# Batch 0's opening stages in halves of the tokens, with GpSimd taking part of the normalizing, and batch 1's scan at eight chosen steps

### What does this kernel compute?

```python
xn = _ln(x, g_ssm, b_ssm)
A_cont = -jnp.exp(log_A)
dt = jax.nn.softplus(jnp.einsum('bsrc,c->bsr', xn, w_dt) + b_dt)
log_a = dt * A_cont
cs = jnp.cumsum(log_a, axis=1)
log_M = cs[:, :, None, :] - cs[:, None, :, :]
M = jnp.where(tmask[None, :, :, None], jnp.exp(log_M), 0.0)
ssm_out = jnp.einsum('btjr,bjrc->btrc', M, xn) + x      # a scan over the tokens
fn = _ln(ssm_out, g_ffn, b_ffn).reshape(b, s, d * d)
h = jax.nn.gelu(fn @ W1 + bb1, approximate=False)
y = (h @ W2 + bb2).reshape(b, s, d, d)
return ssm_out + y
```

### What was edited?

- The tokens of batch 0 go in two halves of 512. The first norm's statistics are combined for tokens 0 to 511 and then for the rest; the step-size chain (abs, exp, ln, exp) works on 64 partitions x 512 elements per half, where the upper 32 rows hold a second copy from which the low part of the decay is made; the broadcast of the decay is one matmul with 64 rows for each half tile instead of four with 32 rows. The scan of half 1 starts from the last column of half 0.
- Each scanned half tile is transposed back and added at once; the second norm's statistics come from bn_stats on VectorE, where ScalarE squared before.
- The copies of transposed tokens out of PSUM are on ScalarE; the affine step after the first norm is on VectorE for half 0 and on ScalarE for half 1. GpSimd normalizes tiles 4 to 7 of batch 0, all of batch 1, and tiles 0 to 3 for the second norm, and does four quarter-width affine steps.
- The loop's first two products wait for half of `fn` only. The rest of half 1 (three scans, five sums, the second norm, four normalizations, transposes, copies, the affine step and half of batch 1's step-size sums) is issued inside steps 0 to 3, the rest of batch 1's decay in steps 4 to 7.
- Batch 1's scan has its feature tiles at steps 11, 19, 24, 36, 39, 47, 52 and 64; load, broadcast, scan, transposes and sum take the steps from one before to two behind. The load of `bb` moves behind the scan.

```diff
-SCAN_AT, SCAN_STEP = 10, 7
+SCAN_STEPS = (11, 19, 24, 36, 39, 47, 52, 64)
@@ readiness of fn
-                eng.wait_ge(fn_rdy, T * (b + 1))
+                eng.wait_ge(fn_rdy, 4 + 2 * T if b else 4 if q in (Q2, Q0) else 4 + T)
+                if q == Q0 and not b:
+                    eng.wait_ge(fn11_rdy, 4)
@@ GpSimd
+            pool.wait_ge(rs_rdy, 2)
+            for i in range(4, T):
+                pool.wait_ge(z_tp[0], i - 1)
+                normalized(zt[:, i % 2, :], xs[0][:, i, :], NORM1, i, z0_rdy)
+            pool.wait_ge(rs_rdy, 3)
+            for i in range(T):
+                nc.gpsimd.tensor_scalar(zt1[:, i, :], xs[1][:, i, :], st[:, NORM1 + 1, RS, i:i + 1],
+                                        st[:, NORM1 + 1, NB, i:i + 1], ALU.mult, ALU.add).then_inc(z_rdy[1], 1)
+            pool.wait_ge(rs_rdy, 4)
+            pool.wait_ge(z_tp[0], T)
+            for i in range(4):
+                if i >= 2:
+                    pool.wait_ge(z_tp[2], i - 1)
+                normalized(zt[:, i % 2, :], xs[0][:, i, :], NORM2, i, z_rdy[2])
+            pool.wait_ge(z_ev[2], 4)
+            for t in range(4, T):
+                x = reg[RF][:, t, 0:HALF]
+                nc.gpsimd.tensor_scalar(x, x, col("g_ffn", t), col("b_ffn", t), ALU.mult, ALU.add).then_inc(fn11_rdy, 1)
@@ TensorE, ahead of the loop
-            for t in range(T):
-                decay_tile(t)
-                token_tile(1, t)
-            states()
-            for i in range(T):
-                row_sums(1, i)
-            for i in range(T):
-                token_tile(2, i)
+            for t in range(5, T):
+                decay_tile(0, t)
+                states(0, t - 3)
+                token_tile(1, t - 4)
+                row_sums(1, t - 5)
+            ...
+            token_tile(1, 7)
+            row_sums(1, 3)
+            decay_tile(1, 0)
+            decay_tile(1, 1)
+            token_tile(2, 0)
+            decay_tile(1, 2)
+            states(1, 0)
+            token_tile(2, 1)
+            ...
+            token_tile(2, 3)
@@ TensorE, in the loop
+            def second_half(gs, k):
+                if (gs, k) == (0, 1):
+                    decay_tile(1, 5)
+                    states(1, 3)
+                ...
+                if (gs, k) == (3, 3):
+                    for i in range(4, T):
+                        token_tile(2, i)
+                    for i in range(4, T):
+                        row_sums(1, i)
@@ VectorE, the scan and the sum of a half tile
+            def scan(h, t):
+                x = xn[0][:, t, h * HALF:(h + 1) * HALF]
+                dve.wait_ge(dec_bc, T * h + t + 1)
+                if h:
+                    dve.wait_ge(aff_rdy, t + 1)
+                    dve.wait_ge(last_rdy, 1)
+                nc.vector.tensor_tensor_scan(x, (tp if h else ps)[0][:, t % 2 * HALF:(t % 2 + 1) * HALF], x,
+                                             last[:, t:t + 1] if h else 0.0, ALU.mult, ALU.add).then_inc(scan_done, 1)
+            def output(h, t):
+                x = xs[0][:, 4 * h:4 * h + 4, t * P:(t + 1) * P]
+                dve.wait_ge(s_tp, T * h + t + 1)
+                nc.vector.tensor_tensor(x, tp[1][:, t % 2 * HALF:(t % 2 + 1) * HALF].rearrange("p (i f) -> p i f", i=4), x,
+                                        ALU.add).then_inc(u_done, 1)
@@ VectorE, in the loop
+            def second_half(gs):
+                if gs == 0:
+                    for t in (5, 6):
+                        scan(1, t)
+                        output(1, t - 2)
+                if gs == 1:
+                    scan(1, 7)
+                    output(1, 5)
+                    moments_2(1, 0)
+                    output(1, 6)
+                    output(1, 7)
+                    moments_2(1, 1)
+                    norm_begin(NORM2, hi)
+                    norm_end(NORM2, 4, hi)
+                if gs == 2:
+                    dve.wait_ge(rs_rdy, 5)
+                    dve.wait_ge(xn1_st[1], 16 * 4)
+                    for i in range(4, T):
+                        z_tile(i)
+                    dve.wait_ge(z_ev[2], T)
+                    for t in (4, 5, 0, 1):
+                        fn_half(t, 1)
```

More of the change, by code:

```diff
@@ L287, in build @@
         u_done = sem("u_done")
-        xn1_st = sem("xn1_st")
+        xn1_st = [sem(f"xn1_st{i}") for i in range(2)]
         sel_rdy = sem("sel_rdy")
@@ L746, in states @@
-            def states():
-                pe.wait_ge(scan_done, T)
-                pe.wait_ge(z_ev, 2 * T)
-                for i in range(T):
-                    if i >= 2:
-                        pe.wait_ge(u_done, i - 1)
-                    transposes(tp[i % 2], lambda t: xn[0][:, t, i * P:(i + 1) * P]).then_inc(s_tp, 1)
+                if n == 0 and i >= 4:
+                    pe.wait_ge(z0_rdy, i - 3)
+                else:
+                    pe.wait_ge(z_rdy[n], i + 1)
+                if n == 0:
+                    if i >= 2:
+                        pe.wait_ge(z_ev[0], i - 1)
+                    dst, src = tp[i % 2], zt[:, i % 2]
+                elif n == 1:
+                    pe.wait_ge(z_ev[0], T)
+                    if i:
+                        pe.wait_ge(z_ev[1], i)
+                    dst, src = tp[0], zt1[:, i]
+                else:
+                    if i == 0:
+                        pe.wait_ge(scan_done, T)
+                    elif i == 1:
+                        pe.wait_ge(dt_v, 3)
+                        pe.wait_ge(dt_abs, 3)
+                    else:
+                        pe.wait_ge(z_ev[2], i - 1)
+                    if i == 4:
+                        pe.wait_ge(u_done, 2 * T)
+                    dst, src = (ps if i < 4 else tp)[i % 2], zt[:, i % 2]
@@ new lines, in token_tile @@
+                if n == 2 and i >= 4:
+                    late = late_zt(i)
+                    transposes(dst, lambda t: late[:, t // 4, t % 4 * P:(t % 4 + 1) * P]).then_inc(z_tp[n], 1)
+                else:
+                    transposes(dst, lambda t: src[:, t * P:(t + 1) * P]).then_inc(z_tp[n], 1)
+            def row_sums(b, i):
+                h, j = divmod(i, 4)
+                pe.wait_ge(z_ev[b], i + 1)
+                if b and i == 0:
+                    pe.wait_ge(dt_v, 1)
+                    pe.wait_ge(dt_abs, 1)
+                if b and i == 4:
+                    pe.wait_ge(z_ev[2], 7)
+                dst = tp[0] if b and h else ps[1]
+                for t in range(T):
+                    last_mm = nc.tensor.matmul(dst[64 * h:64 * h + 64, h * HALF + j * P:h * HALF + (j + 1) * P],
+                                               wgain[:, t, :],
+                                               xn[b][:, t, i * P:(i + 1) * P], start=t == 0, stop=t == T - 1)
+                if j == 3:
+                    last_mm.then_inc(dt_mm, 1)
@@ new lines, in decay_tile @@
+            def decay_tile(h, t):
+                if h == 0 and t == 0:
+                    pe.wait_ge(bsel_rdy, 1)
+                    pe.wait_ge(dtb_rdy, 1)
+                    pe.wait_ge(dec_rdy, 1)
+                if h == 1 and t == 0:
+                    pe.wait_ge(dec_rdy, 2)
+                    pe.wait_ge(z_ev[1], T)
+                if t >= 2:
+                    pe.wait_ge(scan_done, T * h + t - 1)
+                rows = slice(2 * h * R, 2 * (h + 1) * R)
+                nc.tensor.matmul((tp if h else ps)[0][:, t % 2 * HALF:(t % 2 + 1) * HALF], bsel[rows, t * P:(t + 1) * P],
+                                 dec_q[rows], start=True, stop=True).then_inc(dec_bc, 1)
@@ new lines, in states @@
+            def states(h, t):
+                pe.wait_ge(scan_done, T * h + t + 1)
+                if h == 0 and t == 0:
+                    pe.wait_ge(z_ev[0], T)
+                if T * h + t >= 2:
+                    pe.wait_ge(u_done, T * h + t - 1)
+                for j in range(4):
+                    c0 = h * HALF + j * P
+                    last_t = nc.tensor.transpose(tp[1][:, t % 2 * HALF + j * P:t % 2 * HALF + (j + 1) * P],
+                                                 xn[0][:, t, c0:c0 + P], ident[:])
+                last_t.then_inc(s_tp, 1)
@@ new lines, in _ @@
+            for t in range(5, T):
+                states(0, t)
+                token_tile(1, t - 1)
+            token_tile(1, 7)
[6 more added lines that the diff above has]
+            token_tile(2, 1)
+            decay_tile(1, 3)
+            states(1, 1)
+            token_tile(2, 2)
+            decay_tile(1, 4)
+            states(1, 2)
+            token_tile(2, 3)
@@ new lines, in softplus_l, with decay @@
+            def softplus_l(g):
+                rows = parts_of(g)
+                act.wait_ge(dt_exp, g + 1)
+                nc.scalar.activation(sp_l[rows], sp_l[rows], ACT.Ln, bias=1.0).then_inc(dt_ln, 1)
+            def decay(g):
+                rows, dst = parts_of(g), dec_q
+                if g == 2:
+                    act.wait_ge(dec_bc, 2 * T)
+                act.wait_ge(dt_rdy, g + 1)
```

(139 more changed lines are left out.)

459 lines of the change are left out of this document (218 added, 241 removed).

### Where does the old version spend its time?

How to read it: one execution, slowest core, us unless ns; L and a number is a source line. 1 busy time by engine, 2 the same in 40 slices (tenths; PEclk the granted TensorE clock), 3 DMA queues, 4 the chain that set the end, 5 groups by cost and what they waited for, 6 DMA issues and landing times.

```text
span 2320.1 us, 25784 instructions
## 1 busy us (share of the span) xinstructions
PE 2250.4 (97%) x10120; PEld 1854.2 (80%) x10120; DVE 1824.5 (79%) x1784; ACT 1176.0 (51%) x1266; POOL 134.0 (6%) x119
## 2 busy tenths in 40 slices
PE   4979999999999999999999999999999999999999
PEld 3767777778888888888888887888888888888887
DVE  7587888888688888876887789876876788767766
ACT  3565345445465463553544554436754553377442
POOL 1000000000000000000000000000010000000100
PEclk9699999999999999999999999999999999999999
DMA  3436536535646674244352755255357643553652
GB/s 155 163 78 161 140 87 163 139 82 128 172 128 176 222 171 104 62 109 109 91 109 55 200 138 171 37 139 124 64 135 210 188 121 53 129 129 54 153 146 82
DMA packets 149399, 294.55 MB, mean 127 GB/s; under 512 B 6048, under 2 KB 30624, under 8 KB 149280
## 3 DMA queue, kind: packets, MB, share of 16 engines
q0 software_dynamic: 52272, 106.96, 26.5%
q1 hardware_dynamic: 96864, 185.88, 22.7%
q10 hardware_dynamic: 144, 0.06, 0.0%
HBM read 212.92 MB, written 29.36 MB: 104 GB/s over the span
## 4 chain that ended last, share of the span: by engine, by line
PE 86%; DVE 10%; issue 2%; ACT 2%; DMA 0%; DVEq 0%; SPq 0%; ACTq 0%
PE ps L833 82%; PE tp L707 2%; DVE ring_lo L1286 2%; PE ps L725 1%; DVE pb_lo L1286 1%; PE ps L734 1%; DVE pb_raw L1375 1%; DVE pb_raw L1376 1%; DVE pb_raw L1370 1%; DVE vs L1327 1%; DVE reg_w L1314 1%; DVE pb_raw L1374 0%; DVE pb_raw L1369 0%; DVE reg_h L1432 0%; ACT pb_hi L973 0%
## 5 line engine op out<-in xcount | busy, mean ns | idle before, releaser
L833 PE MATMUL ps<-pb_hi,ring_hi 128*128 128x512 f32 x3136 | 970.9, 391 | 25.9 <-DVE pb_lo L1286 20.0
L833 PE MATMUL ps<-pb_lo,ring_hi 128*128 128x512 f32 x3136 | 966.6, 389 | 0.0
L833 PE MATMUL ps<-pb_hi,ring_lo 128*128 128x512 f32 x3136 | 966.3, 389 | 0.0
L833 PEld LDWEIGHTS ps<-pb_hi,ring_hi 128*128 128x128 f32 x3136 | 585.1, 188 | 155.1 <-issue 33.8
L833 PEld LDWEIGHTS ps<-pb_hi,ring_lo 128*128 128x128 f32 x3136 | 589.0, 188 | 123.3
L833 PEld LDWEIGHTS ps<-pb_lo,ring_hi 128*128 128x128 f32 x3136 | 589.1, 188 | 122.9
L951 ACT ACTIVATE ring_hi<-reg_w 128x1024 fp32r<-128x1024 f32 x192 | 203.9, 1062 | 367.6 <-PE ps L833 313.6
L1286 DVE TENSOR_TENSOR ring_lo<-reg_w,ring_hi 128x1024 fp32r<-128x1024 f32 x192 | 234.2, 1220 | 82.8 <-ACT ring_hi L951 82.6
L951 ACT ACTIVATE ring_hi<-reg_h 128x1024 fp32r<-128x1024 f32 x108 | 115.2, 1066 | 288.4 <-PE ps L833 222.0
L1432 DVE TENSOR_TENSOR reg_c<-reg_c,ps 128x1024 f32<-128x1024 f32 x124 | 150.9, 1217 | 119.9 <-PE ps L833 119.9
L973 ACT ACTIVATE pb_hi<-pb_raw 128x1024 fp32r<-128x1024 f32 x116 | 123.1, 1061 | 162.0 <-DVE pb_raw L1376 61.3
(11 more groups left out here) (197 smaller groups left out, 1624.7 us busy)
## 6 DMA issues: line engine op xcount, KB each, us to landing
reg_w<-in_L_conv_W SPq DMA_DIRECT2D x64, 1024.0 KB, 5.2
reg_w<-in_L_conv_W POOLq DMA_DIRECT2D x32, 1024.0 KB, 8.4
reg_h<-reg_h POOLq DMA_DIRECT2D x16, 1024.0 KB, 8.0
reg_f<-reg_f POOLq DMA_DIRECT2D x13, 1024.0 KB, 9.2
reg_f<-x_scratch SPq DMA_DIRECT2D x24, 512.0 KB, 7.2
reg_w<-reg_w POOLq DMA_DIRECT2D x10, 1024.0 KB, 8.0
reg_c<-reg_c POOLq DMA_DIRECT2D x9, 1024.0 KB, 8.0
x_scratch<-reg_c SPq DMA_DIRECT2D x16, 512.0 KB, 6.7
```

Source lines behind the costliest of these rows:

```text
L833: last = nc.tensor.matmul(ps[h][:, e * HALF:(e + 1) * HALF], w[:, e * P:(e + 1) * P], m, start=p in (P1, P5, P2) and k == 0 and i == 0, st ...
```

### How fast was the old version?

| | before |
|---|---|
| median of 3 runs | 2323.91 us (2323.75 to 2326.35) |
| profiled execution, its own time | 2321.9 us |
| span of the profile | 2320.1 us |
| TensorE busy | 2250.4 us, 97% |
| VectorE busy | 1824.5 us, 79% |
| ScalarE busy | 1176.0 us, 51% |
| GpSimd busy | 134.0 us, 6% |
| granted TensorE clock, mean | 0.987 |
| share of the chain that ended last | TensorE 86%, VectorE 10%, issue 2%, ScalarE 2% |

### Faster or slower?

Faster: a run takes 0.7% less time than it did.

| | before | after |
|---|---|---|
| median | 2323.83 us (2321.8 to 2326.35) | 2308.52 us (2303.58 to 2308.9, 4 runs) |
| ratio after / before | | 0.993, 95% interval 0.9916 to 0.9944 |
| profiled execution, span | 2320.1 us | 2306.5 us |

A forecast was written before the change was run, and what follows sets the result against it. The prediction saw no full engine ahead of the loop, where stages follow one another, then TensorE as the limit, except VectorE in the first steps. Its terms, -49 + 18 - 2 = -33 us, gave 2291 us, range 2278 to 2306.

The forecast's parts named there:

- an earlier first product: Ahead of the loop: first product starts with half of fn, near 91 us instead of 139.6, taking 49 us off.
- 18 us given back in the loop's first steps: Steps 0 to 3: the work left for half 1 costs 18 us on VectorE, taken to be already full.
- scan term: In the loop: batch 1's scan at chosen steps may recover 2 us of the 20 us of waits.
- The terms at the start: Opening: first norm starts at half its tiles, 3 us; most of the 13.4 us decay wait goes, about 9.
- Splitting the scan stage: Opening: the scan stage, 2.28 us a tile with a sum behind it, loses its second half in part, about 15 us.
- Taking batch 1's 14.2 us of sums away and halving the second norm's end: Before the first product: 14.2 us of sums leave the path, and half of the norm's end, about 8 us.
- half 1's rest: Steps 0 to 3: scans, sums, statistics, normalizations, affine halves, some 25 us of VectorE; about 7 fill gaps, 18 count.
- the forecast's other side: Opening and steps 0 to 3: slow GpSimd, half-clock TensorE; start gains only 15 us, 25 given back, 2334 us; slower 0.02.

### Why was the prediction wrong?

The direction was right (2308.5 against 2323.8 us, ratio 0.993, 0.9916 to 0.9944), the size was not: 2291 us with a range from 2278 to 2306 was forecast. Its sum was 49 us won by an earlier first product, 18 us given back in the loop's first steps, and 2 us from the new steps of batch 1's scan. All three terms were off. In the traces 29.6 us were won, 28.4 us of them were given back by step 7 of the loop (a step is 24 product instructions), and 12.3 us came between steps 7 and 68.

**The main cause of what was measured is the placement of batch 1's scan inside the loop, not the opening.** In the traces the changed kernel is 1.8 us ahead at step 16 of the loop and 13.5 us ahead at step 68, and it keeps that to the end. The kernel before with nothing but the new scan steps took 2312.9 us (ratio 0.9952, 0.9937 to 0.9967), and gained 11.4 us between those same steps; the new opening with the old scan steps took 2318.0 us (0.9969, 0.9957 to 0.9982), with a lead of only 1.5 us in its trace at step 68. The forecast had 2 us for the scan's steps.

**Why the scan term was missed.** It was set against 20 us of waits that TensorE has for low parts, of which 10.8 us are one wait ahead of the loop, and no working led from them to the 2 us. The durations of the steps had the answer: a step with no side work and no wait takes 5.44 us, 58 such steps are 315.5 us, and steps 10 to 67 took 24.4 us more. TensorE's own work for the scan is 0.68 us of broadcast and 0.91 us of transposes for each of eight tiles, 12.7 us in all. The other 11.7 us were waits. With the new steps the whole excess is 12.7 us in the changed kernel and 13.0 us in the kernel before with the new steps alone. Closeness of the scan's stages is not enough for it: with the same closeness at evenly spaced steps the excess stays at 21.7 us and the kernel takes 2321.2 us (0.9988, 0.9979 to 0.9998), with transposes waiting for scans four times. VectorE does a 2.3 us scan and some 3 us of sum and statistics for each tile. In that evenly spaced kernel four of the scans fall on a step in which VectorE is behind with sums of operands, and there they start late; the chosen steps keep the scans off it.

**Why the first product came at 110 us and not at 91.** The terms at the start held: the first transposes began at 15.9 us instead of 19.4 (3 us forecast), the first broadcast of the decay at 46.2 instead of 59.8, which is 10.1 us more (9 forecast). Two terms did not. Splitting the scan stage was to give 15 us; from the first broadcast to the factors of the second norm it gave 6.1. Taking batch 1's 14.2 us of sums away and halving the second norm's end was to give 22 us; from those factors to the first product it gave 9.8. The sums ran from 105.2 to 119.3 us, but the factors were only ready at 110.8, so no more than 8.5 us of them were on the path. And the copies of half 0's four tiles took from 94.4 to 103.9 us, as long as those of all eight before (120.5 to 130.1), since scans and transposes of half 1 stood between them.

The forecast counted the scan stage by the work of one engine, tile by tile. It took from 47 to 84 us for half 0, because each half tile is a round trip (broadcast, scan, transposes back, sum) over engines whose queues hold batch 1's work in between. From 46 to 84 us VectorE was busy 22.5 of 38 us and waited 11.8 us for transposes. With three row sums of batch 1 moved to where TensorE had been waiting, these waits fell to 8.4 us, the first product came at 106.2 us and the kernel took 2300.2 us (0.9896, 0.988 to 0.9913). The longest of the waits, 4.0 us, stayed: it comes from batch 1's first token tile, for which TensorE waited 3.6 us on GpSimd. The Trainium skill's page "TensorE: Matmul & The Clock Gate" (section "Step-by-step: what each phase is for") says that matmuls stay in program order and only weight loads are pulled ahead; the trace agrees: a scan ended at 69.97 us, and its transposes began only at 71.24, behind the row sum that ran from 68.92 to 70.88.

**Why the 29.6 us that were won did not last.** The forecast charged half 1's rest as VectorE time (25 us, less 7 for gaps), on the ground that VectorE was full there. Its row for that began at 160 us; in steps 0 to 3 themselves VectorE was busy 18.8 of 23.5 us before the change and 34.0 of 44.5 us after it. The limit is a dependency. The loop's first four steps need half of fn, but step 4 needs quarters of both halves, so what counts is when fn is whole. That was at 137.1 us before and at 147 us after: the remaining scans, sums, norm and transposes ran as round trips between the loop's own work and each waited its turn. Step 4 began at 154.6 us, 8.5 us ahead of before, so 21.1 us were gone by then. The kernel with all of that rest ahead of the loop shows it: its first product starts at 135.6 us, 25.6 us later than in the changed kernel, yet it takes 2304.6 us (0.9914, 0.99 to 0.9929) and reaches step 7 1.8 us sooner. The early start was worth nothing.

Between steps 4 and 7 another 7.3 us went. TensorE ran at half clock for some 6 us behind its 4.1 us wait for step 4, which made that step 8.3 us long instead of 5.8. Then batch 1's abs, exp and ln with two table loads hold ScalarE from 164.8 to 169.4 us, right ahead of a high part of the weights and of the copy that frees the PSUM half for step 6; TensorE waits 3.2 us there and again runs at half clock for some 6 us. Without exp and ln the lead is 6.5 us at step 7 and 5.4 us at step 8, instead of 1.2 at both, and the kernel takes 2303.8 us (0.9908, 0.9894 to 0.9923). In the kernel before the change the exp and the ln lay in the loop's first step, from 141.1 to 145.8 us, and ScalarE was idle 1.1 us behind them, so they held nothing up. The Trainium skill's page "ScalarE: Activation LUTs" (section "What ACT_TABLE_LOAD costs") has 1283 ns for the load and about 1380 ns more for a drain; the trace has the 1.28 us, and the next activation starts 0.02 us behind it, so no such drain is seen here.

**What of the forecast's other side came true.** It had TensorE drop to half clock in the starved first steps; that happened (granted clock 0.60 from 152 to 160 us and 0.66 from 170 to 180 us, 1.00 before). It also had GpSimd normalize three times more slowly than ScalarE; that did not come: 1.19 us for a 128x1024 tile against 1.24 us. That GpSimd slows VectorE beside it came true in one place: four affine steps on VectorE took 3.21 us beside GpSimd's and 1.97 us beside ScalarE's.

What stays open is how much the new opening gives by itself: 1.6 us of span in its trace, 6.4 us between the medians of its timed runs, which lie from 2314.7 to 2320.9 us. Either is well under the 11.4 us of the scan's new steps. Open is also whether the chosen steps would do as well with the scan's stages as far apart as before.

### What carries over to other kernels?

Before pricing an earlier start, find the first step that needs the whole of the delayed result; the start counts only up to there, and work that is moved behind it comes back later than if it had been finished first. Price a pipeline of short pieces over several engines by its round trip and by what else stands in the queues between the pieces, not by the busiest engine's sum. For side work inside a loop, take the table of step durations over the free step: it says at once how much is the side work's own and how much is waiting, and here eight chosen steps were worth more than a rebuilt opening. Where the profile names a releaser that the waiting step does not need, read the program for the one that it does need: both long waits in the loop's first steps were put down to another step's operand.

### What did the runs show of the hardware?

- VectorE and GpSimd held each other up when both did affine steps from SBUF to SBUF. Four 128x512 ones on VectorE took 3.21 us beside four of GpSimd, and 1.97 us beside ScalarE; one took 527 ns at the least and 990 ns at the most. Three of GpSimd's took 927 to 1040 ns, for half the elements of a tile that it normalized in 1.19 us without such VectorE instructions beside it. The fourth took 1979 ns; a two-input VectorE instruction, the low part at 107.06 us, started 0.21 us after it, and in the kernel with the rest of half 1 ahead of the loop, where a scan came there instead, the fourth took 931 ns. The Trainium skill's page "SBUF — State Buffer" (section "Who interferes with whom") says that a VectorE instruction of this kind in a two-port mode and a GpSimd one share a port pair, that whichever is issued first holds it for its whole duration and the other waits, and that a VectorE instruction with two SBUF inputs contends with GpSimd's reads too; the trace agrees, the two engines' affine instructions ending in turns (104.47, 105.03, 105.31, 105.95, 106.22, 106.86 us).
- GpSimd's two-scalar affine instruction on 128x1024 floats took 1.19 us, and ScalarE's 1.24 us.
- Two TensorE waits in the loop's first steps, of 4.1 and 3.2 us, were each followed by some 6 us at the lower clock (granted clock 0.60 and 0.66 in the stretches around them), in which a pair of 512-column products took 1.05 us instead of 0.62.
